# One graph-and-transformer layer on one core: four key-value steps put ahead of the first compares, and the experts' bias sum made one bf16 product of exact parts

## The chip, the cores and the metric

The kernel runs on one core of one Trainium2 chip. The core has TensorE (PE, with its weight loads listed apart as PEld), VectorE (DVE), ScalarE (ACT), GpSimd (POOL), SyncE (SP, which here only issues transfers) and 16 DMA engines. The metric is the device time of one execution in microseconds (us); lower is better.

## The reference, cut to what matters

```python
xn = _layernorm(x, axis=-1)                       # x: 6250 nodes x 256
x = x + _L0_gnn_ref(xn, src, dst, ...) + _L0_mix_ref(xn[None], ...)[0]
x = x + _L0_ffn_ref(_layernorm(x, axis=-1)[None], ...)[0]

# gnn: q = tanh(xn Wq + bq), k = xn Wk + bk (25 columns), softmax over each
#      node's incoming edges (206250, sorted by dst), weighted sum of xn[src]
# mix: linear attention
kv = jnp.einsum('blhd,blhe->bhde', k_phi, v)      # over all 6250 nodes
k_sum = k_phi.sum(axis=1)
# ... then out projection, layernorm, feed-forward 256-1024-256, layernorm
# ffn: router, top 2 of 8 experts
for e in range(E):
    h = jax.nn.gelu(tokens @ w1[e] + b1[e], approximate=False)
    y = h @ w2[e] + b2[e]
    out = out + combine[:, e:e + 1] * y
```

The part `combine[:, e] * b2[e]`, summed over the eight experts, is a product of a 128 x 8 by an 8 x 256 matrix in each block of 128 nodes. The change touches it.

## The kernel before, in words

The nodes are cut into 49 blocks of 128 (`NB`). Each engine runs a program of its own; the engines meet at semaphores only. Nothing is scheduled automatically: the order of each engine's work is written out by hand in tables of stage names (`ORDER`, `AHEAD`, `FIRST`), and `in_order` calls, for each name, the function that the engine has for it.

**First part.** SP loads x; DVE makes the norms; ACT normalizes; PE transposes (L802) and makes queries and keys (L814); SP stores the transposed blocks (`xn_turned`), ACT stores the node table. DVE also works out which tiles of 128 edges belong to which block. POOL stores these ranges, three int32 per partition of 128, with three DMAs into `block_range` (L592 to L594), waits for them, and loads them back as one row into `control` (L596). All engines read `control` before they go on (`further_chunks`). The keys, split into bf16 parts, go to DRAM (`node_keys`) and come back by block into `block_keys`.

**Key-value steps.** `kv_step(i)`, stage names `p0` to `p50` (each `+` in a table is the next), makes key and value products of one block (PE L858, 128 x 512), adds the bias (DVE L1229), copies v and makes exp (ACT L682, L684, L686), finishes phi (DVE L1224) and adds the block to the running sum of k and v (PE L845, two steps later than its product). Their inputs are loaded by SP four steps ahead (L482). From p4 on, ACT issues one load of weights per step (L638). These steps stand in `AHEAD` (the front of block 0) and in `FIRST` (the step of block 0), between the other stages.

**Steps of the blocks.** Step s runs three blocks at once. Front of block s+1: compares that make a one-hot matrix (`e0` to `e5`, DVE L1264), keys of the edges (`k0` to `k5`, PE L868, then DVE L1273, L1274, L1278), segment maxima (`g1` to `g4`: PE L884, L888/L889, L893/L894, L898, with DVE scans between). Aggregation of block s: ACT weights (`w0` to `w8`, L702), PE products (`a0` to `a8`, L914), merge on DVE (`mg`, `mh`). Dense part of block s-1: attention, feed-forward, norms, router (`rt`, DVE to L1510), experts (`h0` to `h3` PE L1028 with ACT gelu L760, `y0` to `y3` PE L935, `s0` to `s3` DVE L1418; the last two pairs one step later still).

**The bias sum.** `cT` transposes the 128 x 8 combine weights on PE (L1047), ACT copies them out (`combine_t`, L731), `cb2` multiplies them by the 8 x 256 bias (L1051, one fp32 product, two instructions in the trace), and DVE adds it (L1523).

**Gathers.** POOL issues one indirect DMA per tile (L606): 36 per block, 1764 in all. The rows have two places, so the gathers of block s wait, in groups of six tiles, until PE has used the rows of block s-2 (`m_weights_used`).

After the key-value steps DVE builds the blocks of k and v (`kv_blocks`, L1234 to L1241); PE's q projection of the first dense step (L970) waits for them.

Of the kernel before, what the change touches and what calls it, by code (L numbers as in the profile page):

```python
# [10 lines left out]
BF16 = mybir.dt.bfloat16  # L11
# [7 lines left out]
P = 128  # L19
# [8 lines left out]
GT = 6  # L28
NG = CH // GT
# [12 lines left out]
EXP = 8  # L42
EPS = 1e-5
D_CHAIN = 57
# [21 lines left out]
           w6 k4 f1a f1b e5 f2a f2 ob f2b n2 n3 a5 a6 a7 k5 f3 a8 w7 w8 xmT g1 lg mg h0 h1 h2 rt g2 mh f4 nx y0 cT  # L66
           f5 g3 s0 h3 cb2 y1 s1 g4""".split()


AHEAD = """br e0 e1 f0 e2 + e3 e4 + e5 f1 k0 f2 + + f3 + k1 f4 + + f5 + k2 + + + k3 + + + k4 + + + k5 + + + g1 + g2 + g3 + g4  # L70
           +""".split()
FIRST = """br e0 e1 w0 w1 a0 w2 e2 + a1 w3 e3 + k0 a2 w4 e4 + e5 + a3 w5 k1 f0 + a4 w6 f1 + k2 a5 w7 f2 + a6 w8 f3 + k3 a7
           f4 + a8 f5 mg + mh + k4 + + + k5 + + + g1 + g2 + g3 + g4 + + + + + + +""".split()
# [41 lines left out]
def graph_block(nc, xpad, src_t, dst_t, dst_n, dst_w, dst_e, rowvec, kvvec, qkvec, colvec, wqk, wq, wkv, wo, w1, w2, rw, ew1, ew2, eb2, out):  # L115
    ctx = ExitStack()
    with ctx:
# [19 lines left out]
        blk_rng = nc.dram_tensor("block_range", (3, P), I32).ap()  # L137
# [45 lines left out]
        ctl = sb("control", [1, 3 * P], I32)  # L183
# [14 lines left out]
        s_eb2 = sb("b_expert2", [EXP, D])  # L198
# [53 lines left out]
        ct = sb("combine_t", [EXP, P])  # L252
# [10 lines left out]
        b_c = b_e  # L263
        b_y = [b_d[0], b_a, b_a, b_d[0]]
# [48 lines left out]
        def graph_signals(tag, places, apart):  # L313
# [37 lines left out]
        d_lg, d_nm, d_re, d_cb, d_ct, d_ctT, d_cb2 = [  # L351
            sig("d_" + n) for n in ("logits_ready", "logit_max_ready", "router_exp_ready", "combine_ready",
# [3 lines left out]
        d_chain = sig("d_dve_chain", D_CHAIN)  # L356
        l_chain = sig("late_experts_chain", 2)
# [25 lines left out]
        def further_chunks(eng, body, after_block, before=lambda: None):  # L383
# [4 lines left out]
            with eng.If(total > 0):  # L388
# [3 lines left out]
                with eng.Fori(0, NB) as b:  # L392
                    more = eng.value_load(ctl[0:1, bass.ds(b + P, 1)], min_val=0, max_val=NT // CH)
# [20 lines left out]
        def _(sp):  # L414
# [99 lines left out]
            def further(k, b, c):  # L514
                load_edges(tile_at(b + 2 * P, c * CH), 2, V)
                spread_dst(b + 2 * P, c * CH, 0, 2, V)
# [40 lines left out]
            further_chunks(sp, further, lambda b: sp.nop(), keys_and_state)  # L557
            spread_dst(0, 0, 0, 0, M)
# [7 lines left out]
            in_order(kv_steps(kv_step), order=AHEAD)  # L566
# [8 lines left out]
        def _(pool):  # L575
# [16 lines left out]
            pool.dma_start(blk_rng[0], coli[:, 0]).then_inc(s_blk_w, 16)  # L592
            pool.dma_start(blk_rng[1], coli[:, 1]).then_inc(s_blk_w, 16)
            pool.dma_start(blk_rng[2], coli[:, 2]).then_inc(s_blk_w, 16)  # L594
# [39 lines left out]
        def _(act):  # L634
# [33 lines left out]
            for j in range(len(PAIRS) + 6):  # L668
# [7 lines left out]
            later = iter(((rv, rowvec.broadcast_to([P, R_END])), (s_wq, wq), (s_wo, wo), (s_w1, w1), (s_w2, w2), (s_rw, rw),  # L676
                          (s_e1, ew1), (s_e2, ew2), (s_eb2, eb2)))

            def kv_step(i):
                if i < NB:  # L680
                    act.wait_ge(f_km[0], at(f_km, i))
                    nc.scalar.activation(vaug[:, i % 2, :, 0:P], kv_ps[i % 2][:, D:2 * D].rearrange("p (c n) -> p c n", c=2),  # L682
# [45 lines left out]
            def dense_parts(b):  # L728
# [26 lines left out]
                def gelu(p):  # L755
# [17 lines left out]
                    "cT": lambda: evac(ct[:, :], b_c[0:EXP, 256:256 + P], d_ct, d_ctT),  # L773
# [18 lines left out]
        def _(pe):  # L792
# [159 lines left out]
            def dense_parts(b, par, h, merged, late):  # L952
# [6 lines left out]
                def p_q():  # L959
                    if b == 0:  # L960
                        pe.wait_ge(s_wload, 16 * 9)

                        pe.wait_ge(s_kvm, 1)
                    else:

                        pe.wait_ge(d_eg[0], at(d_eg, b - 1, 1))
# [7 lines left out]
                def p_att():  # L974
                    pe.wait_ge(d_qphi[0], at(d_qphi, b))
# [67 lines left out]
                def p_ct():  # L1043
                    pe.wait_ge(d_cb[0], at(d_cb, b))
# [37 lines left out]
        def _(dve):  # L1082
# [8 lines left out]
            v.memset(kself[:, :], 0.0)  # L1091
            v.memset(carry[:, :, :], -BIG)
# [30 lines left out]
            v.tensor_scalar(iota_b[:, :], i_up[:, 0:P], -1.0, None, ALU.add)  # L1123
# [463 lines left out]
```

## Time and profile before

| | us |
|---|---|
| median of 3 runs | 2511.68 (2511.28 to 2513.72) |
| the profiled execution, its own time | 2506.32 |
| its span, first to last instruction | 2504.4 |
| TensorE busy | 2383.4 (95%) |
| VectorE, ScalarE, GpSimd busy | 1749.7, 1733.4, 1700.8 |
| mean granted TensorE clock | 0.975 |

A row of the timeline begins with the start in us from the span's start and a duration; `x8` means that eight like instructions were merged; the bracket at the end tells how long the engine was idle before it, and what ended that. A matmul's duration includes a tail that the next one overlaps, so the cost of a PE row is the distance to the start of the next row.

### The profile page before, as it was taken

Reading aid. Unit: us, or ns where it says so; the run is one execution under the profiler, and the core shown is the slowest. Engines: PE = TensorE matmul, PEld = TensorE weight load, DVE = VectorE, ACT = ScalarE, POOL = GpSimd, SP = SyncE. Lnnn points to the kernel's source line nnn. Section 1 sums busy time; section 2 is a strip of 40 time slices with the busy share of each in tenths; the row PEclk is TensorE's granted clock in tenths of the full one; section 3 lists DMA queues with packets and bytes.
Section 4 is the critical chain, followed back from the end, with each engine's and each line's share of the span. In section 5 each row is a group of like instructions: output and inputs, shape, how many; then the busy total and the mean of one; then the engine's idle time right before and its main releaser. Section 6 shows DMA issues by size and latency. Waiting matters only on the chain.

```text
span 2504.4 us, 46711 instructions
## 1 busy us (share of the span) xinstructions
PE 2383.4 (95%) x14755; PEld 2018.7 (81%) x14756; DVE 1749.7 (70%) x5958; ACT 1733.4 (69%) x5570; POOL 1700.8 (68%) x1782
## 2 busy tenths in 40 slices
PE   6589899999999999999999999999999999999997
PEld 6446688888888888888888888888888888888886
DVE  7344577777776777777777777777777677777754
ACT  4256676777777767777777677777776777777762
POOL 1276477777777777777777777777777777777600
PEclk7599999999999999999999999999999999999998
DMA  8885355555555555555555555555565555555500
GB/s 270 221 285 153 101 174 147 153 171 146 164 161 149 175 148 153 171 146 164 160 149 175 147 153 171 146 165 159 150 175 147 154 170 146 164 161 150 144 12 5
DMA packets 180133, 391.70 MB, mean 156 GB/s; under 512 B 57597, under 2 KB 115561, under 8 KB 173097
## 3 DMA queue, kind: packets, MB, share of 16 engines
q0 software_dynamic: 84880, 257.04, 36.7%
q1 hardware_dynamic: 87032, 116.79, 15.2%
q10 hardware_dynamic: 7968, 14.83, 2.0%
q8 instruction: 119, 1.95, 0.3%
q14 instruction: 134, 1.09, 0.1%
HBM read 367.12 MB, written 21.39 MB: 155 GB/s over the span
## 4 chain that ended last, share of the span: by engine, by line
PE 77%; DVE 17%; issue 3%; DMA 2%; ACT 1%; SPq 0%; DVEq 0%; ACTq 0%
PE bank_agg L914 18%; PE bank_d L1028 11%; PE bank_agg L935 8%; PE bank_d L1001 7%; PE bank_d L1008 7%; PE bank_d L935 6%; PE bank_extra L1028 3%; PE bank_d L858 3%; DVE ln_small L1408 3%; PE bank_scores L868 2%; PE bank_d L970 2%; DVE ln_small L1409 2%; DVE ln_small L1397 2%; PE bank_d L990 2%; PE bank_d L977 1%
## 5 line engine op out<-in xcount | busy, mean ns | idle before, releaser
L606 POOL DMA_INDIRECT gathered_rows<-node_table,src_idx x1764 | 1692.4, 959 | 602.3 <-issue 561.5
L914 PE MATMUL bank_agg<-gathered_rows,weights 128*128 128x258 f32 x3528 | 829.6, 385 | 2.9 <-ACT weights L702 2.9
L914 PEld LDWEIGHTS bank_agg<-gathered_rows,weights 128*128 128x128 f32 x3528 | 653.6, 191 | 90.1 <-ACT weights L702 3.7
L713 ACT ACTIVATE far_mask<-iota_b,dst_local_negated 128x128 bf16<-128x128 bf16 x1764 | 540.2, 395 | 22.2 <-DVE dst_local_negated L1257 17.5
L702 ACT ACTIVATE weights<-far_mask,exp_bias 128x128 f32<-128x128 bf16 x1764 | 539.3, 390 | 2.9 <-PE bank_agg L914 2.9
L731 ACT ACTIVATE xn_t<-bank_d 128x256 f32<-128x256 f32 x147 | 56.5, 384 | 377.3 <-PE bank_d L956 377.3
L1028 PE MATMUL bank_d<-xn_t,w_expert 128*128 128x128 f32 x2352 | 288.8, 280 | 0.0
L1028 PEld LDWEIGHTS bank_d<-xn_t,w_expert 128*128 128x128 f32 x2352 | 271.7, 193 | 1.2
L1001 PE MATMUL bank_d<-xn_t,w_ff 128*128 128x128 f32 x1568 | 189.5, 280 | 0.9 <-ACT xn_t L731 0.9
L935 PE MATMUL bank_d<-w_expert,h_ff 128*128 128x256 f32 x784 | 190.1, 385 | 0.0
L1278 DVE TENSOR_REDUCE scores<-score_products 128x6 f32<-128x450 f32 x294 | 182.8, 622 | 10.1
L1001 PEld LDWEIGHTS bank_d<-xn_t,w_ff 128*128 128x128 f32 x1568 | 180.5, 193 | 1.6 <-ACT xn_t L731 1.6
L1274 DVE TENSOR_TENSOR score_products<-bank_scores,gathered_rows 128x450 f32<-128x450 f32 x294 | 180.9, 615 | 0.0
L1008 PE MATMUL bank_d<-w_ff,h_ff 128*128 128x256 f32 x784 | 177.3, 379 | 0.0
L1418 DVE SCALAR_TENSOR_TENSOR block_rows<-bank_agg,router,block_rows 128x256 f32<-128x256 f32 x196 | 94.9, 484 | 107.4 <-PE bank_agg L935 103.9
L746 ACT ACTIVATE h_ff<-bank_d,col_vectors 128x128 f32<-128x128 f32 x392 | 112.0, 368 | 82.4 <-PE bank_d L1001 82.4
L760 ACT ACTIVATE h_ff<-bank_d,col_vectors 128x128 f32<-128x128 f32 x588 | 163.4, 360 | 6.0 <-PE bank_d L1028 5.5
L935 PEld LDWEIGHTS bank_d<-w_expert,h_ff 128*128 128x128 f32 x784 | 144.9, 190 | 21.1
L1008 PEld LDWEIGHTS bank_d<-w_ff,h_ff 128*128 128x128 f32 x784 | 145.2, 190 | 17.7
L1264 DVE TENSOR_SCALAR onehot_t<-onehot_t,node_id 128x768 bf16<-128x768 int16 x294 | 134.4, 472 | 10.0 <-DMA onehot_t<-dst_row 5.0
L868 PEld LDWEIGHTS bank_scores<-block_keys,onehot_t 128*128 128x128 bf16 x1764 | 89.9, 98 | 57.5 <-DMA block_keys<-node_keys 22.8
L868 PE MATMUL bank_scores<-block_keys,onehot_t 128*128 128x78 bf16 x1764 | 102.5, 199 | 24.9 <-DMA block_keys<-node_keys 21.9
(232 smaller groups left out, 3105.1 us busy)
## 6 DMA issues: line engine op xcount, KB each, us to landing
onehot_t<-dst_row SPq DMA_DIRECT2D x49, 1152.0 KB, 7.5
gathered_rows<-node_table,src_idx POOLq DMA_INDIRECT x1764, 2.8
own_rows<-node_table SPq DMA_DIRECT2D x49, 128.5 KB
xn_t_loaded<-xn_turned SPq DMA_DIRECT2D x49, 128.0 KB, 2.8
block_x<-in_xpad SPq DMA_DIRECT2D x49, 128.0 KB
block_x<-node_table SPq DMA_DIRECT2D x49, 128.0 KB
out<-result SPq DMA_DIRECT2D x49, 128.0 KB
block_x<-xn_turned SPq DMA_DIRECT2D x45, 128.0 KB
```

The source lines that it names most:

```text
L606: nc.gpsimd.indirect_dma_start(out=rows[:, par, j, :], out_offset=None, in_=table, in_offset=bass.IndirectOffsetOnAxis(ap=src_i[:, place, ...
L702: ins = nc.scalar.activation(wgt[:, j % (RING * PT), :], farm[:, j, :], ACT.Exp, bias=ebias[:, par, j:j + 1], scale=-BIG)
L713: ins = nc.scalar.activation(farm[:, j, :], iota_b[:, :], ACT.Abs, bias=ndl[:, j:j + 1])
L760: ins = nc.scalar.activation(hex_[p][:, e, m, :], b_h[p][:, (2 * e + m) * P:(2 * e + m + 1) * P], ACT.Gelu, bias=cv[:, c:c + 1])
L868: ins = pe.matmul(b_s[g % 2][:, j * KEYS:(j + 1) * KEYS], onehot[:, par, g * GT + j, :], kcur[:, par, :], start=True, stop=True)
L914: ins = pe.matmul(b_a[:, 0:n], wgt[:, j % (RING * PT), :], rows[:, par, j, 0:n], start=(j == 0), stop=(j == CH - 1))
L935: ins = pe.matmul(b_y[p][:, e * D:(e + 1) * D], hex_[p][:, e, m, :], s_e2[:, 2 * p + e, m, :], start=(m == 0), stop=(m == 1))
L1001: ins = pe.matmul(b_d[1 + half][:, m % 4 * P:(m % 4 + 1) * P], s_w1[:, c, m * P:(m + 1) * P], xt[:, c, :], start=(c == 0), stop=(c == 1))
L1008: ins = pe.matmul(b_d[0][:, 0:D], hff[:, m, :], s_w2[:, m, :], start=(m == 0), stop=(m == FC - 1))
L1028: ins = pe.matmul(b_h[p][:, (2 * e + m) * P:(2 * e + m + 1) * P], s_e1[:, 2 * p + e, c, m * P:(m + 1) * P], xt[:, c, :], start=(c == 0), s ...
L1274: v.tensor_tensor(prod, found[:, :, 0:3 * SM].rearrange("p t (a k) -> p t a k", a=3), rows[:, par, tiles, CQ:CQ + SM].unsqueeze(2).broadca ...
L1278: ins = v.tensor_reduce(score[:, tiles], pflat[:, :].rearrange("p (t k) -> p t k", t=GT), AX.X, ALU.add)
```

## The change

Four things are edited.

1. `AHEAD` begins with four key-value steps, ahead of `br e0 ...`; `FIRST` ends with four fewer. SP issues the loads of steps p0 and p1 ahead of the first two spreads of `dst`.
2. The combine weights are split on DVE into three bf16 parts (new stage `cp` after `rt`, five instructions), written three times each into 96 columns laid out in three strips of 32; the bias is split once into three bf16 parts in 96 rows (`split_b2`, nine DVE instructions ahead of `kv_blocks`). The 96-row product of the two holds all nine products of parts. Transposition and product are bf16. The bias is loaded nine times (17 weight loads instead of 9).
3. The block ranges are stored from 64 partitions instead of 128 (`BLK`).
4. PE's wait for `kv_blocks` moves from `q` to `att`.

```diff
-ORDER = """... h0 h1 h2 rt g2 mh f4 nx y0 cT f5 g3 s0 h3 cb2 y1 s1 g4""".split()
-AHEAD = """br e0 e1 f0 e2 + e3 e4 + e5 f1 k0 f2 + + f3 + k1 ...
+ORDER = """... h0 h1 h2 rt cp g2 mh f4 nx y0 cT f5 g3 s0 h3 cb2 y1 s1 g4""".split()
+AHEAD = """+ + + + br e0 e1 f0 e2 + e3 e4 + e5 f1 k0 f2 + + f3 + k1 ...
...
-            pool.dma_start(blk_rng[0], coli[:, 0]).then_inc(s_blk_w, 16)
+            pool.dma_start(blk_rng[0], coli[0:BLK, 0]).then_inc(s_blk_w, 16)
...
+            for i in range(2):
+                kv_step(i)
             spread_dst(0, 0, 0, 0, M)
             spread_dst(1, 0, 1, 1, M)
...
-                    pe.transpose(b_c[0:EXP, 256:256 + P], rt[:, 1, :], identf[:, :]).then_inc(d_ct[0], 1)
+                    pe.transpose(ct_ps, cparts[:, :], identb[:, :]).then_inc(d_ct[0], 1)
...
-                    pe.matmul(b_c[:, 0:D], ct[:, :], s_eb2[:, :], start=True, stop=True).then_inc(d_cb2[0], 1)
+                    pe.matmul(b_c[:, 0:D], ct[:, :], s_b2p[:, :], start=True, stop=True).then_inc(d_cb2[0], 1)
...
+            def split_b2():
+
+                dve.wait_ge(s_wload, 16 * 17)
+                _, _, link, close = chain_of(dve, b_chain, 0)
+                for i in range(3):
+                    r = slice(32 * i, 32 * i + 3 * EXP)
+                    for _ in range(i):
+                        link(v.tensor_copy(s_b2p[r, :], s_eb2[r, :]))
+                        link(v.tensor_tensor(s_eb2[r, :], s_eb2[r, :], s_b2p[r, :], ALU.subtract))
+                    link(v.tensor_copy(s_b2p[r, :], s_eb2[r, :]))
+                close()
...
+                def combine_parts():
+                    part = [cparts[:, 0:CB].rearrange("p (i r) -> p i r", i=3)[:, :, EXP * a:EXP * (a + 1)] for a in range(3)]
+                    over = lambda t: t.unsqueeze(1).broadcast_to([P, 3, EXP])
+                    dve.wait_ge(d_cb[0], at(d_cb, b))
+                    link(v.tensor_copy(part[0], over(rt[:, 1, :])))
+                    link(v.tensor_tensor(rt[:, 2, :], rt[:, 1, :], part[0][:, 0, :], ALU.subtract))
+                    link(v.tensor_copy(part[1], over(rt[:, 2, :])))
+                    link(v.tensor_tensor(rt[:, 2, :], rt[:, 2, :], part[1][:, 0, :], ALU.subtract))
+                    v.tensor_copy(part[2], over(rt[:, 2, :])).then_inc(d_cp[0], 1)
```

PE at the beginning of the front of block 0, before: L858 are key-value products, L868 the first keys, L845 the sums of k and v.

```order
L858 MATMUL bank_d<-block_rows,block_x 128x512 x4
L868 MATMUL bank_scores<-block_keys,onehot_t 128x78 x6
L845 MATMUL bank_d<-v_and_one,xn_t 128x129 x2
L858 MATMUL bank_d<-block_rows,block_x 128x512 x2
L845 MATMUL bank_d<-v_and_one,q_min 128x129 x2
```

The same place in the changed kernel, where these lines are L870, L880 and L857.

```order
L870 MATMUL bank_d<-block_rows,block_x 128x512 x4
L857 MATMUL bank_d<-v_and_one,xn_t 128x129 x2
L870 MATMUL bank_d<-block_rows,block_x 128x512 x2
L857 MATMUL bank_d<-v_and_one,q_min 128x129 x2
L870 MATMUL bank_d<-block_rows,block_x 128x512 x2
L857 MATMUL bank_d<-v_and_one,xn_t 128x129 x2
L870 MATMUL bank_d<-block_rows,block_x 128x512 x2
L857 MATMUL bank_d<-v_and_one,q_min 128x129 x2
L870 MATMUL bank_d<-block_rows,block_x 128x512 x2
L880 MATMUL bank_scores<-block_keys,onehot_t 128x78 x6
```

Six key-value products and four sums stand ahead of the first keys, where two products stood.

DVE in the step of a middle block, before: the end of the router (L1510), then the scans of `g2` and the merge `mh`.

```order
L1509 TENSOR_SCALAR router<-iota,router_small,router 128x8
L1510 TENSOR_TENSOR router<-router 128x8
L1296 SCALAR_TENSOR_TENSOR carry_rows<-tile_of_one_segment,bank_max 1x36
L1297 SCALAR_TENSOR_TENSOR carry_rows<-tile_of_one_segment,bank_max 1x36
L1335 SCALAR_TENSOR_TENSOR aggregate<-own_rows,softmax_cols,bank_agg 128x257
```

The same place in the changed kernel (L1540 was L1510, L1326 was L1296).

```order
L1539 TENSOR_SCALAR router<-iota,router_small,router 128x8
L1540 TENSOR_TENSOR router<-router 128x8
L1547 CAST combine_parts<-router 128x3x8
L1548 TENSOR_TENSOR router<-router,combine_parts 128x8
L1549 CAST combine_parts<-router 128x3x8
L1550 TENSOR_TENSOR router<-router,combine_parts 128x8
L1551 CAST combine_parts<-router 128x3x8
L1326 SCALAR_TENSOR_TENSOR carry_rows<-tile_of_one_segment,bank_max 1x36
L1327 SCALAR_TENSOR_TENSOR carry_rows<-tile_of_one_segment,bank_max 1x36
L1365 SCALAR_TENSOR_TENSOR aggregate<-own_rows,softmax_cols,bank_agg 128x257
```

Five small instructions stand between the router and the scans. On PE nothing moves in a block's step: the transposition (L1059, before L1047) and the product (L1063, before L1051) keep their places with other shapes and types.

## Rows read from the trace of the kernel before

**Rows 1.** The page: busy time of each engine, and the chain's shares.

```profile
PE 2383.4 (95%) x14755; PEld 2018.7 (81%) x14756; DVE 1749.7 (70%) x5958; ACT 1733.4 (69%) x5570; POOL 1700.8 (68%) x1782
...
PE 77%; DVE 17%; issue 3%; DMA 2%; ACT 1%; SPq 0%; DVEq 0%; ACTq 0%
```

**Rows 2.** Timeline of PE in two block steps, twenty steps apart.

```profile
310.26 0.69 PE L1051 MATMUL bank_extra<-b_expert,combine_t 8*128 8x256 f32 x2
...
1207.69 0.37 PE L868 MATMUL bank_scores<-block_keys,onehot_t 128*128 128x78 bf16 x6
1207.89 1.98 PE L914 MATMUL bank_agg<-gathered_rows,weights 128*128 128x258 f32 x8
...
1218.61 0.27 PE L1047 MATMUL bank_extra<-ident_f,router 128*8 128x128 f32 x1
1218.82 0.17 PE L893 MATMUL bank_max<-ident_f,carry_rows 1*36 1x1 f32 x1
...
1218.95 2.05 PE L1028 MATMUL bank_d<-xn_t,w_expert 128*128 128x128 f32 x16
1220.93 0.69 PE L1051 MATMUL bank_extra<-b_expert,combine_t 8*128 8x256 f32 x2
1221.55 1.99 PE L935 MATMUL bank_agg<-w_expert,h_ff 128*128 128x256 f32 x8
```

**Rows 3.** Timeline of the weight loads (PEld), the load behind L1051.

```profile
1221.55 1.59 PEld L935 LDWEIGHTS bank_agg<-w_expert,h_ff 128*128 128x128 f32 x8 [0.33 <-issue]
```

**Rows 4.** Timeline of DVE in the same step: router, then `g2`.

```profile
1213.92 0.17 DVE L1507 CAST router_small<-router_idx 128x2 f32<-128x2 uint32 x1
...
1216.96 0.22 DVE L1296 TENSOR_TENSOR_SCAN carry_rows<-tile_of_one_segment,bank_max 1x36 f32<-1x36 f32 x1 [2.14 <-PE bank_max L889]
```

**Rows 5.** Timeline of ACT in the same step: the phi of the next dense block.

```profile
1224.86 0.63 ACT L737 ACTIVATE q_min<-bank_d,bq_negated 128x128 f32<-128x128 f32 x2 [0.83 <-PE bank_d L970]
```

**Rows 6.** Timeline of POOL: first gathers of blocks 3 and 4.

```profile
277.91 0.94 POOL L606 DMA_INDIRECT gathered_rows<-node_table,src_idx  x1 [38.69 <-PE bank_agg L914]
...
323.42 0.94 POOL L606 DMA_INDIRECT gathered_rows<-node_table,src_idx  x1 [0.51 <-issue]
```

**Rows 7.** The gathers' line, ns min/median/max, and their waits: total, times, longest.

```profile
L606 POOL DMA_INDIRECT gathered_rows<-node_table,src_idx x1764: 941/947/1232, 101.3 to 2371.1; - x196
...
DMA to landing us min/median/max: 2.7/2.8/7.5
...
POOL gathered_rows L606 <- issue: 561.5, 1762, 24.0
```

**Rows 8.** Timeline of DVE in step 1: the fifth group of scores (`k4`), then `n2`.

```profile
286.42 0.18 DVE L1273 TENSOR_REDUCE start_scores<-bank_scores 128x6 f32<-128x18 f32 x1
...
292.08 0.42 DVE L1479 TENSOR_TENSOR block_rows<-bank_d,block_rows 128x256 f32<-128x256 f32 x1 [2.38 <-PE bank_d L1008]
```

**Rows 9.** DMA issues of the first 150 us: KB each, us to landing.

```profile
block_range<-range_cols_i POOLq DMA_DIRECT2D x3, 0.5 KB, 10.8
```

**Rows 10.** Busy time by stretch: us, PE, PEld, DVE, ACT, POOL, granted clock, DMA share, GB/s.

```profile
60.00:66.00 6.00, 6.00 (x31) 6.00 (x31) 0.31 (x2) 3.92 (x8) 0.00 (x0) 0.50 0.96 32
```

**Rows 11.** Timeline of PE from the first part to the end of the key-value steps.

```profile
78.63 1.95 PE L814 MATMUL bank_d<-forward_max,block_x 128*128 128x50 f32 x8 [4.74 <-ACT block_x L658]
...
119.92 0.57 PE L868 MATMUL bank_scores<-block_keys,onehot_t 128*128 128x78 bf16 x6 [21.94 <-DMA block_keys<-node_keys]
...
121.29 3.20 PE L858 MATMUL bank_d<-block_rows,block_x 128*128 128x512 f32 x4
...
254.07 0.71 PE L845 MATMUL bank_d<-v_and_one,xn_t 128*128 128x129 f32 x4
...
258.65 0.71 PE L845 MATMUL bank_d<-v_and_one,xn_t 128*128 128x129 f32 x4
```

**Rows 12.** Timeline of DVE: the first stage `br`, and the first `qphi` behind `kv_blocks`.

```profile
108.03 0.29 DVE L1249 TENSOR_TENSOR segment_breaks<-dst_windows 36x129 f32<-36x129 int32 x1 [5.60 <-issue]
...
270.17 0.61 DVE L1443 SCALAR_TENSOR_TENSOR q_min<-bank_d,bq_plus,q_min 128x128 f32<-128x128 f32 x2 [2.33 <-ACT q_min L741]
```

More of the change, by code:

```diff
@@ L28 @@
 GT = 6
+BLK = 64
 NG = CH // GT
@@ L42 @@
 EXP = 8
+CB = 96
 EPS = 1e-5
-D_CHAIN = 57
+D_CHAIN = 61
 M_CHAIN = 9
@@ L136, in graph_block @@
         tile_rng = nc.dram_tensor("tile_range", (2, NT), F32).ap()
-        blk_rng = nc.dram_tensor("block_range", (3, P), I32).ap()
+        blk_rng = nc.dram_tensor("block_range", (3, BLK), I32).ap()
         rows = sb("gathered_rows", [P, 2, CH, ROW])
@@ L197, in graph_block @@
         s_e2 = sb("w_expert2", [P, EXP, 2, D])
-        s_eb2 = sb("b_expert2", [EXP, D])
+        s_eb2 = sb("b_expert2", [CB, D])
+        s_b2p = sb("b_expert2_parts", [CB, D], BF16)
+        cparts = sb("combine_parts", [P, CB], BF16)
+        identb = sb("ident_b", [P, P], BF16)
         rv = sb("row_vectors", [P, R_END])
@@ L350, in graph_block @@
                                           ("xm_transposed", 1), ("xm_t_ready", 1))]
[L351 to L352 removed]
+        d_lg, d_nm, d_re, d_cb, d_cp, d_ct, d_ctT, d_cb2 = [
+            sig("d_" + n) for n in ("logits_ready", "logit_max_ready", "router_exp_ready", "combine_ready", "combine_parts_ready",
                                     "combine_transposed", "combine_t_ready", "combine_b2_ready")]
@@ L392, in further_chunks @@
                 with eng.Fori(0, NB) as b:
-                    more = eng.value_load(ctl[0:1, bass.ds(b + P, 1)], min_val=0, max_val=NT // CH)
+                    more = eng.value_load(ctl[0:1, bass.ds(b + BLK, 1)], min_val=0, max_val=NT // CH)
                     with eng.If(more > 0):
@@ L565, in _ @@
                 load_xt(s, s)
-            in_order(kv_steps(kv_step), order=AHEAD)
+            in_order(kv_steps(kv_step), order=[stage for stage in AHEAD if stage not in ("p0", "p1")])
             for s in range(NB):
@@ L676, in _ @@
             later = iter(((rv, rowvec.broadcast_to([P, R_END])), (s_wq, wq), (s_wo, wo), (s_w1, w1), (s_w2, w2), (s_rw, rw),
-                          (s_e1, ew1), (s_e2, ew2), (s_eb2, eb2)))
+                          (s_e1, ew1), (s_e2, ew2),
+                          *((s_eb2[32 * i + EXP * j:32 * i + EXP * (j + 1), :], eb2) for i in range(3) for j in range(3))))
             def kv_step(i):
@@ L681, in kv_step @@
                     act.wait_ge(f_km[0], at(f_km, i))
+                    if i == 0:
+                        act.wait_ge(f_xs[1], 16 * len(range(1, len(PAIRS), 4)))
                     nc.scalar.activation(vaug[:, i % 2, :, 0:P], kv_ps[i % 2][:, D:2 * D].rearrange("p (c n) -> p c n", c=2),
@@ L1123, in _ @@
             v.tensor_scalar(iota_b[:, :], i_up[:, 0:P], -1.0, None, ALU.add)
+            v.tensor_copy(identb[:, :], identf[:, :])
             v.tensor_scalar(iota8[:, :], i_up[:, 0:EXP], -1.0, None, ALU.add)
@@ L1228, in kv_step @@
                         dve.wait_ge(s_kvload, 16 * 3)
+                        dve.wait_ge(f_xs[0], 16 * len(range(0, len(PAIRS), 4)))
                     v.tensor_tensor(kb[i % 2], kv_ps[i % 2][:, 0:D], f_bk[:, :], ALU.add).then_inc(f_km[0], 1)
+            def split_b2():
[8 more added lines that the diff above has]
+                close()
             def kv_blocks():
+                split_b2()
                 dve.wait_ge(f_acc[0], at(f_acc, NB - 1))
@@ L1526, in dense_parts @@
                 parts.update({"qphi": q_phi, "att": attention, "o": norm_1, "ob": beside_ff, "n2": norm_2, "n3": norm_3, "nx": add_normed, "lg": logits,
-                              "rt": router, "cb2": add_b2})
+                              "rt": router, "cp": combine_parts, "cb2": add_b2})
                 return parts
```

33 lines of the change are left out of this document (19 added, 14 removed).

## Prediction

> **What bounds the kernel now.** I read the page first. TensorE is busy for 95% of the span, and the chain that ended last runs through it for 77%, through VectorE for 17% [rows 1]. Next I read PE's timeline over one block step. L1051 begins at 310.26 in step 2 and at 1220.93 twenty steps later, so a step takes 910.67 / 20 = 45.53 us [rows 2]. PE stands still in it only shortly, so time taken off PE's own queue comes off the step, unless something else then becomes late.
>
> The third view is POOL's timeline, and it matters more than its 68% busy share tells. A gather takes 0.95 us, and between two of them lie (561.5 - 24.0) / 1761 = 0.31 us of issue [rows 7]. Thirty-six of them fill a step: from the first gather of block 3 to that of block 4 are 323.42 - 277.91 = 45.51 us, and ahead of the latter POOL was idle for 0.51 instead of 0.31 us [rows 6]. So POOL waits for PE only 0.20 us per step, and its own pace is about 45.3 us. Two engines run at nearly one pace, with PE ahead as the slower one.
>
> **The product and the transposition.** On PE, L1051 costs the distance to the next row, 1221.55 - 1220.93 = 0.62 us [rows 2]. The new product has 256 columns in bf16. The nearest bf16 row is L868: six products of 78 columns from 1207.69 to 1207.89, 0.20 / 468 = 0.43 ns per column [rows 2], so 0.11 us. That saves 0.51 us. The old product works on 8 rows of the array only, and the weight load behind it began after 0.33 us of waiting [rows 3]. If a product on 96 rows still has that wait behind it, the saving is 0.62 - 0.11 - 0.33 = 0.18 us. This is the lower bound. I take 0.51, because the bf16 products of L868 on 128 rows are followed by fp32 products without a wait in their distance.
>
> The Trainium skill (TensorEngine Tiling (Array Packing), section Key Properties) says that a change of tiling mode drains TensorE, while changing only the tile does not. The trace agrees as far as it goes, with the 0.33 us behind the 8-row product [rows 3]. By that rule a product on 96 rows needs no other mode than its neighbours, and the sum would be the upper case; without the rule it lies anywhere between the two.
>
> The transposition (L1047) of 128 columns in fp32 costs about what one of the sixteen 128-column instructions of L1028 costs, 1.98 / 16 = 0.12 us [rows 2]; at 0.43 ns per column it is 0.055. It saves 0.05 us (0 to 0.12). What stays is the way into the small transpositions of `g3` behind it. Both together: 0.56 us a block (0.23 to 0.74), and 49 blocks give 27.4 us (11 to 36).
>
> **What the DVE split costs.** Five instructions of 8 or 24 columns stand ahead of `g2`, the merge and what follows. The nearest row is a cast at 0.17 us [rows 4], and with the chain between them I count 0.2 each, 1.0 us. DVE waits 2.14 us for PE just there [rows 4], so this is hidden; without that cover it would cost up to 1.0 us a step, 49 us. The split would have to take over 0.43 us per instruction to come out of its cover. The transposition itself waits for it, but stands behind `y0` on PE, some 2 us after DVE has it. ACT's copy out has 128 columns as before. ACT's chain from there to the next phi has 0.83 us of idle time ahead of L737 [rows 5]; a saving of 0.56 fits in it, and 0.27 us remain for whatever a copy on 96 partitions costs more. In the last block the saving counts too.
>
> **What POOL allows.** If PE's step falls to 44.97 us and POOL keeps 45.3, POOL falls back by 0.35 us a step, and over the 45 steps from block 3 to block 48 by 16 us. Is there room? Block 3's gathers begin at 277.91 [rows 6]; tile 29, the last of the group that `k4` needs, is issued 29 x 1.26 = 36.5 us later and lands within 3.8 us of that, at 318.2 [rows 7]. `k4` reads it one step after the row at 286.42, at 331.95 [rows 8]: 13.7 us of room. Behind it DVE has 2.38 us idle ahead of `n2` [rows 8]. So POOL can fall back by 16 us before PE feels it, which is just what happens in the last step. The cap on the loop is 46 x 0.20 + 16 = 25 us from these blocks and 1.7 us from the other three. I take 26.5 us for the loop.
>
> **The first part.** The three stores of `block_range` carry 0.5 KB each and take 10.8 us to land [rows 9]. While they are out, from 60 to 66 us, the DMA engines are busy for 0.96 of the time and move 32 GB/s [rows 10]; ACT waits for buffers, and PE stands still for 4.74 us before 78.63 [rows 11]. With half the elements I expect the stall to go. It is worth 0 (if other stores cause it) to 4.74; I take 4, since the low rate stands where these stores stand.
>
> **The four steps.** PE idles 21.94 us before the first keys at 119.92 [rows 11]. A key-value step costs (258.65 - 254.07) / 2 = 2.29 us at the end of `FIRST` [rows 11], so four fewer there give 9.2 us. In return the first keys move back: DVE reaches its first stage at 108.03 [rows 12], four steps of 2.3 to 3.2 us (the latter a product at the low clock [rows 11]) take it to 117 to 121, compares and the first mask about 2 more, so the keys come near 123 instead of 119.92. Against these 3 us stands the slow first product, 3.20 instead of about 1.8 us, which moves into the gap. ACT's masks, hidden before, cost about 1. Net 6.5 us, between 1 and 10. SP's two loads ahead of the spreads delay these by about 1 us, less than the slip already counted.
>
> **Splitting the bias.** Nine instructions of 256 columns at 0.42 us, as L1479 has [rows 8], are 3.8 us ahead of `kv_blocks`. The first `qphi` behind it waited 2.33 us for ACT [rows 12], and with the wait moved from `q` to `att` PE's `q` and ACT's part come earlier. I charge 1 us (0 to 2). The eight extra loads are 8 KB each; with `cp`'s two clears and one copy at the start I count nothing, since DVE waits for x there; uncovered they cost under 1 us.
>
> **The sum.** 26.5 + 4 + 6.5 - 1 = 36 us. The profiled execution took 2506.3 us around a span of 2504.4, so the changed one takes 2470. The median of the runs lies 5.4 above it: 2475.7. What a measurement can tell from no change is about 0.2%, 5 us.
>
> **Rivals.**
> - *The wait behind the narrow product stays.* For it: only fp32 rows show what follows small shapes. Against it: 96 rows is wider than any shape with a wait. The loop gives 11 us, the rest 9.5: 2491. Chance 0.10.
> - *Another engine takes the place of PE in the loop*: ACT's 0.83 us ahead of L737 is eaten by a longer copy, or gathers become the bound soon. The loop gives 0 to 15: about 2495. Chance 0.09.
> - *The first part gives nothing*, the transfers stall it wherever it begins, and only the loop gains: 2485. Chance 0.08.
> - *Slower: gathers held up by DVE.* One gather took 1.232 us where the median is 0.947 [rows 7], so something can hold one up by 0.285. If each of the five new instructions did that, POOL's step would be 45.3 + 1.4 = 46.7 us. POOL has 16 us of room, so 46 x (46.7 - 45.53) - 16 = 38 us are lost against 9.5 won: 2540. It decides above 46.1 us, 0.16 per instruction. Against it: the router's small instructions stand at the same place beside gathers of median length. Chance 0.04. The Trainium skill (SBUF — State Buffer, section 🔬 SBUF: two separate sides) says that while VectorE runs a two-port mode, which an fp32 `tensor_copy` within SBUF starts, GpSimd cannot write descriptors; three of the five are such copies, if small ones.
> - *The forecast*, 2462 to 2484: chance 0.69.
>
> The range 2462 to 2497 holds these but the slower one and the worst of the second. Faster by over 0.2%: 0.93; within: 0.03; slower: 0.04.
>
> **What would show it.** PE's rows: product to the next row about 0.11 us, the step 45.0 us; DVE's wait before the scans of `g2` near 1.1 instead of 2.14; gathers without the 0.51, and `k4` of the last blocks just in time. No 4.74 us stall of PE near 78, first keys near 119 in absolute time (123 less the 4 won), and `q` of block 0 near 257 instead of 266.9. I am wrong if the weight load behind the new product still waits 0.33 us, if POOL's gathers lengthen, or if key-value products wait longer for their loads because the weights' transfers now begin earlier.

## The result, and the profile after

The changed kernel takes 2495.98 us (median of 4 runs, 2492.83 to 2496.68) against 2512.7 for the kernel before, run beside it. The ratio is 0.9933, with a 95% interval of 0.9921 to 0.9945. The direction was right, but the gain is 16.7 us where the forecast said 36. The profiled execution took 2492.83 us around a span of 2491.0; the one of before had taken 2506.3 around 2504.4, so the two traces differ by 13.4 us.

First the page of the changed kernel: busy time and the chain that ended last, which answer to [rows 1].

```profile
PE 2354.6 (95%) x14706; PEld 2006.2 (81%) x14707; DVE 1784.4 (72%) x6215; ACT 1734.9 (70%) x5570; POOL 1714.0 (69%) x1782
...
POOL 47%; PE 27%; issue 16%; DVE 7%; DMA 2%; ACT 1%; DVEq 0%; POOLq 0%; ACTq 0%
```

The busy shares look as before. The chain doesn't: it ran through PE for 77%, and now through POOL for 47%, with 16% of "issue", which is the time between two gathers. Another engine sets the end.

PE's timeline in the middle of a block step of the changed kernel (start, duration, line, tiles), which answers to [rows 2, 3]:

```profile
1198.76 0.22 PE L1059 MATMUL bank_extra<-ident_b,combine_parts 128*96 128x128 bf16 x1
1198.91 0.17 PE L905 MATMUL bank_max<-ident_f,carry_rows 1*36 1x1 f32 x1
...
1199.04 2.05 PE L1040 MATMUL bank_d<-xn_t,w_expert 128*128 128x128 f32 x16
1200.92 0.28 PE L1063 MATMUL bank_extra<-b_expert_parts,combine_t 96*128 96x256 bf16 x1
1201.04 0.60 PE L947 MATMUL bank_agg<-w_expert,h_ff 128*128 128x256 f32 x2
```

From the bf16 product to the next row are 1201.04 - 1200.92 = 0.12 us, as forecast (0.11, and 0.62 before). The transposition costs 0.15 instead of 0.21, and the sixteen instructions of L1040 behind the small transpositions 1.88 instead of 1.98. On PE the change does what it says, and a little more. The weight load behind the product, which answers to [rows 3], no longer waits:

```profile
1200.93 1.60 PEld L947 LDWEIGHTS bank_agg<-w_expert,h_ff 128*128 128x128 f32 x8
```

The same product, L1063, in four steps: two neighbours early, two neighbours in the middle of the span.

```profile
344.36 0.28 PE L1063 MATMUL bank_extra<-b_expert_parts,combine_t 96*128 96x256 bf16 x1
...
389.16 0.28 PE L1063 MATMUL bank_extra<-b_expert_parts,combine_t 96*128 96x256 bf16 x1
...
1246.62 0.28 PE L1063 MATMUL bank_extra<-b_expert_parts,combine_t 96*128 96x256 bf16 x1
```

Early a step takes 389.16 - 344.36 = 44.80 us, 0.7 less than the 45.53 before. From 1200.92 to 1246.62 it takes 45.70 us, more than before. Counted over the trace, the first fourteen steps take 44.7 to 44.8 us but for one of 45.2, and nearly all of the next 32 take 45.7.

What ends each late step shows on DVE: first the row of one late step, then the sum over the span in the waits (us in total, times, longest). `L1303` is the first instruction of `k0` to `k5`; here it is that of `k4`.

```profile
1179.46 0.18 DVE L1303 TENSOR_REDUCE start_scores<-bank_scores 128x6 f32<-128x18 f32 x1 [3.22 <-DMA gathered_rows<-node_table,src_idx]
```

```profile
DVE start_scores L1303 <- DMA gathered_rows<-node_table,src_idx: 108.4, 36, 4.1
...
DVE carry_rows L1326 <- PE bank_max L901: 43.8, 47, 2.6
```

DVE waits for gathered rows 108.4 us in all. Its wait ahead of the scans of `g2`, which hides the five new instructions, shrank to 43.8 / 47 = 0.93 us (2.14 in [rows 4]); the five take 0.17 to 0.21 us each and are hidden, as forecast. The wait ends as the rows land: from block 17 on, `k4` starts 2.9 to 3.4 us after the gather of tile 29, the last that it reads, was issued (3.9 in the last block).

POOL's timeline of the changed kernel: block 3's first gather, and two gathers 36 places apart in the middle.

```profile
267.41 0.94 POOL L614 DMA_INDIRECT gathered_rows<-node_table,src_idx  x1 [31.30 <-PE bank_agg L926]
...
1199.25 0.95 POOL L614 DMA_INDIRECT gathered_rows<-node_table,src_idx  x1 [0.30 <-issue]
...
1244.94 0.94 POOL L614 DMA_INDIRECT gathered_rows<-node_table,src_idx  x1 [0.30 <-issue]
```

After 267.41 POOL never rests: every gather follows the one before it by the 0.30 us of issue. It needs 1244.94 - 1199.25 = 45.69 us for a block. A table of three stretches says the same for all engines (busy us and instructions of PE, PEld, DVE, ACT, POOL; granted clock, DMA share, GB/s):

```profile
300.00:800.00 500.00, 491.35 (x3181) 427.36 (x3180) 380.13 (x1337) 374.81 (x1220) 380.60 (x392) 1.00 0.55 158
1200.00:1700.00 500.00, 483.88 (x3130) 418.63 (x3130) 373.91 (x1315) 365.03 (x1189) 379.96 (x395) 1.00 0.55 158
1700.00:2200.00 500.00, 484.16 (x3124) 418.66 (x3125) 374.81 (x1313) 365.93 (x1193) 379.96 (x395) 1.00 0.55 158
```

PE falls from 491 busy us in 500 to 484 once the room is used up; POOL is at 380 throughout; clock and DMA don't move.

Last the end of the key-value steps, with the split of the bias: its first and last row on DVE, and PE's first product behind it.

```profile
251.09 0.27 DVE L1257 CAST b_expert_parts<-b_expert 24x256 bf16<-24x256 f32 x1
...
254.02 0.28 DVE L1257 CAST b_expert_parts<-b_expert 24x256 bf16<-24x256 f32 x1
```

```profile
258.99 0.56 PE L989 MATMUL bank_d<-kv_blocks,q_min 128*128 128x132 f32 x1 [6.16 <-DVE q_min L1473]
```

The nine instructions take 3.2 us, and PE's `att` behind them waits 6.16 us.

### The profile page after: what moved, and what is told of

Same layout as the page of the kernel before. It is cut to its first block, busy times and chain, and to the rows that moved or that the text cites. A ratio compares the mean times of both kernels' runs of the same rounds, so it can differ in the third digit from the quotient of the medians.

```text
span 2491.0 us, 46881 instructions
## 1 busy us (share of the span) xinstructions
PE 2354.6 (95%) x14706; PEld 2006.2 (81%) x14707; DVE 1784.4 (72%) x6215; ACT 1734.9 (70%) x5570; POOL 1714.0 (69%) x1782
## 4 chain that ended last, share of the span: by engine, by line
POOL 47%; PE 27%; issue 16%; DVE 7%; DMA 2%; ACT 1%; DVEq 0%; POOLq 0%; ACTq 0%
POOL gathered_rows L614 47%; PE bank_agg L926 6%; PE bank_d L1040 4%; PE bank_d L870 3%; PE bank_d L1013 2%; PE bank_agg L947 2%; PE bank_d L1020 2%; PE bank_d L947 1%; PE bank_d L826 1%; PE bank_extra L1040 1%; PE bank_d L857 1%; DVE ln_small L1438 1%; PE bank_scores L880 1%; DVE block_rows L1448 1%; DMA xn_turned<-block_x 1%
## 5 line engine op out<-in xcount | busy, mean ns | idle before, releaser
L1040 PE MATMUL bank_d<-xn_t,w_expert 128*128 128x128 f32 x2352 | 290.8, 281 | 0.0
L1040 PEld LDWEIGHTS bank_d<-xn_t,w_expert 128*128 128x128 f32 x2352 | 273.6, 194 | 1.1
L1303 DVE TENSOR_REDUCE start_scores<-bank_scores 128x6 f32<-128x18 f32 x294 | 50.0, 170 | 113.9 <-DMA gathered_rows<-node_table,src_idx 108.4
L1294 DVE TENSOR_SCALAR onehot_t<-onehot_t,node_id 128x768 bf16<-128x768 int16 x294 | 122.7, 431 | 5.1
L880 PEld LDWEIGHTS bank_scores<-block_keys,onehot_t 128*128 128x128 bf16 x1764 | 90.1, 98 | 35.9 <-issue 13.7
```

Of the source, the lines that this page charges most:

```text
L1040: ins = pe.matmul(b_h[p][:, (2 * e + m) * P:(2 * e + m + 1) * P], s_e1[:, 2 * p + e, c, m * P:(m + 1) * P], xt[:, c, :], start=(c == 0), s ...
L1294: v.tensor_scalar(onehot[:, par, g * GT:(g + 1) * GT, :].rearrange("p a b -> p (a b)"), spread[par][:, g * GT * P:(g + 1) * GT * P], node, ...
```

## The experiments

Theory 1, formed from these rows: the stream of gathers on POOL became the bound, and what holds it up is not the new work on DVE. The rivals: the five new DVE instructions give back what the product saved (2), or the landing of rows or DVE itself is the bound (3). Ratios are to the kernel before, run on the same chip.

**Each part alone.** The kernel before with the product part only:

```diff
+ CB = 96, BLK = 64; parts, bf16 transposition, bf16 product, split_b2, "cp" behind "rt"
  (AHEAD and FIRST stay as before; SP's order and the wait for s_kvm stay)
```

> The kernel before with the product part alone (parts, bf16 transposition and product; split of the bias at the end of the key-value sums; block ranges of 64 entries, since the parts don't fit beside 128), and no step moved ahead. Theory 1 (the stream of row gathers on POOL is the bound from about block 14 on): PE's step is 0.75 us shorter only while DVE still finds the gathered rows ready, 17.2 us of room used up; then 45.7 us a step against 45.5 before. Room won 14, given back 32 x 0.17 + 12 x 0.5 us by the gathers' slower pace, split 3 us: net -3 to -6 us, ratio 0.998 to 1.0. Forecast on record (POOL keeps a 45.3 us pace): -25 us or so, ratio 0.990. Rival 2 (the five DVE instructions cost what the product gives): steps of 45.7 us from the second on, not only from the 14th, and slower than before by 0 to 10 us.

Measured: 2511.27 us (11 runs), ratio 0.999 (0.9981 to 0.9999). Its steps begin at 44.7 and nearly all stand at 45.7 us from the twentieth on. This run also carries the shorter stores of the block ranges and the split of the bias. Together they give 0.3 to 4.8 us, where the forecast counted 26.5 + 4 - 1 = 29.5 for these three terms. Two of its stretches:

```profile
300.00:800.00 500.00, 491.89 (x3186) 428.27 (x3185) 381.28 (x1345) 372.31 (x1214) 380.53 (x393) 1.00 0.55 157
1200.00:1700.00 500.00, 483.30 (x3120) 418.35 (x3119) 374.05 (x1314) 363.71 (x1185) 379.91 (x395) 1.00 0.55 158
```

And with the first part only:

```diff
+ AHEAD = "+ + + + br e0 ...", BLK = 64, SP's first two loads ahead of the spreads, s_kvm waited for in p_att
  (product, transposition and bias stay fp32; no split, no "cp")
```

> The kernel before with the first part alone: four key-value steps ahead of the first compares, 64 entries of block ranges, the wait for the key-value sums moved; the bias product and its router weights stay fp32. Theory 1: PE and POOL step together at 45.5 us as before, so what the start gives stays to the end: 14 to 15 us (the 11.3 us by which the second block's dense work begins earlier in the changed kernel, plus 3.3 us for the split that is not there), ratio 0.9943. If the forecast's split of the gain were right: 9.5 us of it or less, ratio 0.996.

Measured: 2501.1 us, ratio 0.9948 (0.9935 to 0.9962), 13 us less than before. Nearly all its steps take 45.5 us. So three quarters of the whole gain come from the part that was forecast at a quarter.

**The five DVE instructions taken out.**

```diff
 def combine_parts():
+    if not (isinstance(b, int) and b == 0):
+        for _ in range(4):
+            link(dve.nop())
+        dve.nop().then_inc(d_cp[0], 1)
+        return
```

> The changed kernel, where the five DVE instructions that make the parts of the router weights are left out from the second block of dense work on (the product then takes the first block's parts, so the output's bias sum is that of other rows). PE's work is that of the changed kernel. Theory 1: the gathers are held up by other DVE instructions than these five, so steps of 45.6 to 45.8 us from block 15 on stay, and the time within 3 us of the changed kernel (ratio 0.992 to 0.9945). Rival 2 (the new DVE instructions hold up the gathers or DVE): steps back at 45.3 to 45.5, 8 to 17 us less than the changed kernel, ratio 0.987 to 0.990.

Measured: 2496.39 us, ratio 0.9931 (0.9918 to 0.9945), the same as the changed kernel. The group of the first instruction of `k0` to `k5` on its page (busy, mean ns | idle before it):

```profile
L1303 DVE TENSOR_REDUCE start_scores<-bank_scores 128x6 f32<-128x18 f32 x294 | 50.0, 170 | 111.1 <-DMA gathered_rows<-node_table,src_idx 106.3
```

It waits as long for the rows without the five as with them. The changed kernel's own trace says the same: 78 gathers overlap one of the five, and none of these takes over 0.96 us. Rival 2 is out.

**One gather less, after and before.**

```diff
-for j in range(g * GT, (g + 1) * GT):
+for j in range(g * GT, (g + 1) * GT - (free is not None and g == NG - 1)):
  (DVE waits for one landing less in the last group)
```

> The changed kernel, where from the third block on 35 of the 36 row gathers are issued (the last tile keeps the rows of an earlier block: it leaves out the messages of a few edges in the rare block that fills 36 tiles). All other work is there. Theory 1 (POOL's gathers are the bound): POOL's need falls by about 1.27 us a step to 44.4, PE's 44.8 us step is then the bound in every step, 32 x 0.9 = 29 us less than the changed kernel and the last steps' difference: ratio 0.979 to 0.983. Rival 3 (DVE or the rows' landing is the bound, POOL only waits with them): at most 5 us less than the changed kernel, ratio over 0.991.

Measured: 2463.99 us, ratio 0.9803 (0.979 to 0.9816). 1.25 us less on POOL per block give 32 us less than the changed kernel. But for two of 45.1, the steps take 44.7 to 44.8 us up to the last two; the chain is PE's again, and POOL rests a little ahead of a block's first gather:

```profile
PE 75%; DVE 19%; issue 3%; DMA 2%; ACT 1%; DVEq 0%; ACTq 0%
```

```profile
1211.35 0.95 POOL L614 DMA_INDIRECT gathered_rows<-node_table,src_idx  x1 [0.52 <-issue]
```

> The kernel before, where from the third block on 35 of 36 row gathers are issued (it leaves out the messages of a few edges in the rare block that fills 36 tiles). Theory 1: before, PE is the bound and POOL just keeps up, so the steps stay at 45.5 us and the time within 3 us of before (ratio 0.999 to 1.001). If POOL had been the bound there too, the steps would fall to 44.4 or to PE's own pace, and 10 us or more would go. Beside the changed kernel with 35 gathers (ratio 0.9803), this gives what both parts of the change are worth where POOL has room: 12 us for the first part and 36 us less than that for the product.

Measured: 2509.79 us, ratio 0.9995 (0.9984 to 1.0007). The same edit is worth nothing in the kernel before. There POOL turns it into rest:

```profile
1189.30 0.94 POOL L606 DMA_INDIRECT gathered_rows<-node_table,src_idx  x1 [1.76 <-PE bank_agg L914]
```

So the bound did change from PE to POOL. Rival 3 allowed at most 5 us for the first of these runs. The landing of a gather hasn't changed either (median 2.8 us in [rows 7]); this is its row among the DMA issues on the changed kernel's page:

```profile
gathered_rows<-node_table,src_idx POOLq DMA_INDIRECT x1764, 2.8
```

Rival 3 is out. The two runs together tell what the change is worth where POOL has room: 0.9803 / 0.9995 = 0.981, some 48 us. With 13 of them from the first part, the product's part is worth about 35.

**A small copy for the last gather, no branch.**

```diff
 gather_chunk(par, par, M, None if first else free)     # 35 gathers
+if not first:
+    pool.dma_start(spare[0:1, s:s + 1], blk_rng[0:1, 0:1]).then_inc(M["gat"][par][NG - 1], 16)
```

> The changed kernel, where from the third block on the last of the 36 gathers is a copy of 4 bytes (it leaves out the messages of a few edges in the rare block that fills 36 tiles), with no branch: the same number of transfers is issued and waited for. Theory 1: POOL's step falls by the difference of 0.945 and about 0.53 us, from 45.7 to 45.3 us, room then lasts to about block 30 and the rest goes at 45.3: 15 to 20 us less than the changed kernel, ratio 0.985 to 0.988. If what is paid is the number of transfers and not POOL's time, no change from 0.9933.

Measured: 2467.98 us, ratio 0.9831 (0.9817 to 0.9844). That is 28 us less than the changed kernel, more than the 15 to 20 expected. The copy takes 565 ns and, unlike a gather, no 0.30 us of issue stands ahead of it:

```profile
L621 POOL DMA_DIRECT2D spare<-block_range x47 | 26.5, 565 | 0.1
```

The number of transfers is the same as in the changed kernel, so their number is not what is paid. The bytes of one gather in 36 go too, but the other gathers land after 2.8 us as before; what changed for the rest of the kernel is POOL's time. This run also has fewer lengthened gathers, 3.3 a block of over 0.98 us where the changed kernel has 4.9.

**The split spread out.**

```diff
 def kv_step(i):
+    if 32 <= i < 42:
+        if i == 32:
+            dve.wait_ge(s_wload, 16 * 17)
+        next(splits)       # one instruction of split_b2 each
 def kv_blocks():
-    split_b2()
```

> The changed kernel, where the nine DVE instructions that split the bias stand one by one at key-value steps 32 to 40 and no longer in a chain ahead of the key-value sums' last step. In the changed kernel the third block's gathers waited 31.3 us for the second block's first aggregation, which stands behind that chain. So the 3.25 us of the chain come off PE's and POOL's start both: 3 us less than the changed kernel (ratio 0.991 to 0.9935), though POOL stays the bound. If the front of DVE has no room for them, or the wait is another, no change (0.993 to 0.994).

Measured: 2495.16 us, ratio 0.9931 (0.9912 to 0.995). The step from the first block's `q` to the second's takes 47.0 us in its profile and in that of the last experiment below, which spreads the split too. With the chain in place it takes 49.9 in the changed kernel's profile and 48.4, 48.4 and 48.7 in three others. So the step itself is 1.4 to 3 us shorter, but where `q` of the first block begins differs by 5 us and more between profiles, and the medians of the whole time differ by 0.8 us within an interval of 5 to either side. Whether the chain costs its 3 us of the whole time stays open.

**What lengthens a gather.** A kernel of its own, with ten stretches of 24 gathers beside one kind of DVE instruction each:

```diff
+v.tensor_tensor(dst[:, i, :], src_a[:, :], src_b[:, :], ALU.mult)           # "two"; ten such kinds
+nc.gpsimd.indirect_dma_start(out=rows[0:m, j, :], in_=table, in_offset=...)  # 24 beside each
```

> Not the reference's work: ten stretches of 24 row gathers (128 rows of 284 values; 64 and 16 rows in the last two), each beside one kind of DVE instruction without a pause. Theory 1: alone 0.945 us each with 0.30 between; beside DVE instructions with two SBUF inputs longer (up to one DVE instruction's time, here 0.5 to 0.6 us, is waited for by each), beside the compare of packed int16 too; beside one with a PSUM input, a reduction and the f32 one-input kinds unchanged. Rival: any busy DVE lengthens a gather alike, or none does and the long ones in the kernel have another cause (DMA rings, landings).

The stretches in order: DVE idle; two SBUF inputs; one f32 input; one PSUM and one SBUF input; `scalar_tensor_tensor` on two SBUF inputs; the compare of packed int16; a reduction; a cast to bf16; then 64 and 16 rows a gather with DVE idle. Busy us of DVE and POOL (instructions):

```profile
4.00:35.00 31.00, 0.00 (x0) 22.87 (x24) 1.00 0.93 305
36.00:73.00 37.00, 24.82 (x46) 28.12 (x24) 1.00 0.34 93
74.00:107.00 33.00, 29.86 (x90) 24.57 (x24) 1.00 0.38 103
108.00:139.00 31.00, 24.63 (x46) 22.69 (x24) 1.00 0.40 108
140.00:196.00 56.00, 27.77 (x46) 43.41 (x24) 1.00 0.23 61
197.00:229.00 32.00, 21.92 (x66) 23.85 (x24) 1.00 0.38 105
231.00:262.00 31.00, 23.88 (x46) 22.69 (x24) 1.00 0.41 111
263.00:296.00 33.00, 29.89 (x90) 24.57 (x24) 1.00 0.37 103
297.00:327.00 30.00, 0.00 (x0) 21.61 (x24) 1.00 0.23 56
328.00:357.00 29.00, 0.00 (x0) 20.15 (x24) 1.00 0.08 15
```

Divided by 24, the gathers take 0.95 us beside an idle DVE, 1.17 in the second stretch, 1.02 beside one f32 input or the cast, 0.99 beside the compare, and 0.945 beside PSUM reads and reductions. But most streams ended ahead of their 24 gathers, and the gathers behind a stream take 0.95 us again. Beside the stream itself they took 1.30 or 1.31 us with two SBUF inputs (15 of 16), 1.03 with one f32 input and with the cast, 1.02 with the compare, and 0.945 with PSUM reads and reductions. Three of those beside two SBUF inputs:

```profile
41.55 1.31 POOL L91 DMA_INDIRECT rows<-in_table,ix  x1 [0.30 <-issue]
43.17 1.30 POOL L91 DMA_INDIRECT rows<-in_table,ix  x1 [0.30 <-issue]
44.78 1.31 POOL L91 DMA_INDIRECT rows<-in_table,ix  x1 [0.30 <-issue]
```

The expectation held for two inputs, the compare, PSUM and the reduction, and missed the f32 one-input kinds, which lengthen gathers too. The kernel was run once. The Trainium skill (SBUF — State Buffer, section 🔬 SBUF: two separate sides) says that a DVE instruction with two SBUF inputs excludes a GpSimd one that reads SBUF until it is over; the 1.31 against 0.945 agrees. In the changed kernel a gather that begins while a compare is in progress can be long as well. POOL first, then DVE:

```profile
1207.99 1.09 POOL L614 DMA_INDIRECT gathered_rows<-node_table,src_idx  x1 [0.30 <-issue]
1209.39 1.07 POOL L614 DMA_INDIRECT gathered_rows<-node_table,src_idx  x1 [0.30 <-issue]
```

```profile
1207.86 0.41 DVE L1294 TENSOR_SCALAR onehot_t<-onehot_t,node_id 128x768 bf16<-128x768 int16 x1
1209.21 0.42 DVE L1294 TENSOR_SCALAR onehot_t<-onehot_t,node_id 128x768 bf16<-128x768 int16 x1
```

Counted over blocks 3 to 48, all 225 gathers of over 0.98 us began while DVE was at work: 87 in a compare, 125 in an instruction with two SBUF inputs, and 13 in the merge L1365, right ahead of one (L1520). Before there were 184, 48 of them in compares, and again none beside an idle DVE. But the same instruction doesn't always lengthen a gather. Of those that began in L1434, which has two SBUF inputs, 49 of 75 were long; before, where the line is L1404, none of 42. So the kind of the instruction alone doesn't decide; when the gather starts within it matters too.

**A kernel that computes all and beats both.** POOL reads how many tiles a block's edges fill and skips the last two gathers where they hold none of them:

```diff
+full = pool.value_load(ctl[0:1, 3 * BLK + s:3 * BLK + s + 1], min_val=0, max_val=NT)
+with pool.If(full > CH - last):
     for j in range(CH - last, CH):
         one(par, place, G, g, j)
+with pool.Else():
+    for j in range(CH - last, CH):
+        pool.dma_start(spare[...], blk_rng[0:1, 0:1]).then_inc(G["gat"][place][g], 16)
```

> The changed kernel with the bias split spread over key-value steps and one thing more: POOL reads how many tiles a block's edges fill, and where that is 34 or fewer (44 of the 49 blocks of these inputs) it issues two copies of 4 bytes in place of the last two gathers. All of the reference is computed. A small copy took POOL 0.52 to 0.58 us in the changed kernel's trace where a gather takes 0.945. Theory 1 (POOL is the bound, every 0.1 us of its step counts until PE's 44.74 us is reached): two copies give 2 x 0.4 = 0.8 us, less the load of the number and the branch, which no trace here shows. If these cost under 0.3 us together, 20 us less than the changed kernel (ratio 0.985); if they cost 0.8 us or more, no gain or slower than it. If POOL is not the bound: no change in either case.

Measured: 2471.46 us, ratio 0.9844 (0.9831 to 0.9857): 39 us less than before and 22 to 25 less than the changed kernel (by the ratios and by the medians). It also spreads the split and stores four ranges of 49 entries. Its POOL timeline at the end of a block:

```profile
1213.41 0.95 POOL L612 DMA_INDIRECT gathered_rows<-node_table,src_idx  x1 [0.30 <-issue]
1214.36 1.10 POOL L631 DMA_DIRECT2D spare<-block_range  x2
1216.14 1.01 POOL L612 DMA_INDIRECT gathered_rows<-node_table,src_idx  x1 [0.67 <-issue]
```

The two copies follow the gather without a pause, and 0.67 us instead of 0.30 stand ahead of the next block's first gather. That is so up to about block 24; in the later blocks 0.30 stand there again. So load and branch cost POOL at most 0.4 us a step at first, and later nothing that shows. From the last gather's end to the next one's start are 1216.14 - 1214.36 = 1.78 us; two gathers with their issue would be 2 x 1.25 + 0.30 = 2.80. One microsecond a step is enough to bring the steps to 44.8 us and the chain back to PE (71%).

## Why the prediction was wrong

*The product and the transposition*: right in mechanism, too low in size. 0.50 us on the product and 0.06 on the transposition are there. Two more terms of 0.10 us each were not forecast: the sixteen instructions behind the small transpositions take 1.88 instead of 1.98 us, and the eight behind the product 1.83 instead of 1.93 up to the next row. The steps that PE sets take 44.77 instead of 45.53 us, 0.76 less where 0.56 were forecast. Over 48 blocks that is 36 us, which agrees with the 35 of the runs with 35 gathers. No weight load waits 0.33 us behind the new product, so the first rival is out; the rule of the Trainium skill on tiling modes (TensorEngine Tiling (Array Packing), section Key Properties) pointed to this case, and the trace agrees with its 0.12 us. Rows and type changed together, though, so no run tells which of the two took the wait away.

*The DVE split*: right. The five instructions are hidden, and leaving them out changes nothing that the runs can tell.

*What POOL allows* is the step that failed. It said that POOL's own pace is about 45.3 us whatever PE does, and that the cap on the loop lay at 25 us. The room was judged well: 13.7 us forecast, and in the trace the gathers' issue came nearer to `k4` by 13.5 us from block 3 on until DVE began to wait. The pace was not. The working took the 0.51 us ahead of block 4's first gather [rows 6] for every step's; of the 44 blocks behind that one only three have it, and the others have 0.30 and no rest. It could be read from the kernel before that nothing was to spare: the gathers' group on its page has a mean of 959 ns, where the working went by the median, 947.

```profile
L606 POOL DMA_INDIRECT gathered_rows<-node_table,src_idx x1764 | 1692.4, 959 | 602.3 <-issue 561.5
```

With the 0.305 us of issue [rows 7], 36 gathers need 36 x (0.959 + 0.305) = 45.5 us, which is PE's step.

More than that, the working took the pace for a constant of POOL. Before, the 36 gathers need 45.5 us; where one gather is left out, 35 need 44.0 (POOL rests 1.76 us instead of 0.30), which with one gather more would be the forecast's 45.3. In the changed kernel they need 46.0 on average in blocks 3 to 13 and 45.7 later. In the changed kernel with 35 gathers, where POOL isn't the bound, they need 44.5 and not 44.0. The difference lies in lengthened gathers: those of over 0.98 us are 4.9 a block in the changed kernel, 4.0 before. So the 13.5 us of room went in a dozen steps at over 1.2 us each, instead of lasting over 45 steps at 0.35. After that each step is 0.17 us longer than before, not 0.2 shorter. The first gathers of block 48, before and after, close the sum with those of block 3 (277.91 and 267.41):

```profile
2326.89 0.95 POOL L606 DMA_INDIRECT gathered_rows<-node_table,src_idx  x1 [0.31 <-issue]
```

```profile
2328.15 0.95 POOL L614 DMA_INDIRECT gathered_rows<-node_table,src_idx  x1 [0.30 <-issue]
```

POOL took 2048.98 us for these 45 blocks before and 2060.74 after, 11.8 us more. That eats nearly all of the 13.5. In all, between the second block's `q` and that of the last, the loop gained 2.5 us (2138.0 to 2135.5), not 26.5.

The rival that came true is *another engine takes the place of PE*, at its lower half, with the price it named, 0 to 15 us for the loop. It got 0.09, though the prediction itself held that two engines run at nearly one pace. The measured 2495.98 us lies inside the range, just within the slow end, but only because this rival's price was let into it; the sum's 36 us and its mechanism for the loop didn't come true. The rival *gathers held up by DVE* had a true mechanism and the wrong culprits: casts of 24 columns do nothing that can be measured. The Trainium skill's rule on copies within SBUF (SBUF — State Buffer, section 🔬 SBUF: two separate sides) shows in the kernel of its own, where casts of 450 columns without a pause made a gather 1.03 us long, but not with these.

*The first part*: forecast 4 + 6.5 = 10.5 us without the split of the bias; the experiment, which has no split, gave 13 (9.5 to 16), so the sum of these two terms stands within the error. Singly they are less sure. POOL's wait for the stores of `block_range` was 18.5 and 17.2 us in two profiles with 128 entries and 15.0 to 17.2 in seven with 64, so the shorter stores gave some 1 to 2 us, not 4, and of PE's stall of 4.74 us near 78, which was to go, 2.56 are left. The first keys came at 120.16 instead of 119.92, so absolutely where they were, and not 1 us earlier. `q` of block 0 began at 251.8, before the 257 forecast, but at 256 to 262 in five other profiles with the same start, and at 259.5 with the first part alone: one profile tells this term to no better than 5 us. *The split of the bias* was forecast at 1 us; the chain takes 3.2 on DVE, and what it costs of the whole time stays open.

What stays open is also why more gathers are held up in the changed kernel. It isn't the five instructions, and not the shorter step as such: the three runs whose steps take 44.8 us to the end have 3.3, 4.3 and 6.7 long gathers a block. They have different numbers of gathers and copies, so their gathers meet DVE's instructions at other moments. That it is this meeting fits the count above and the kernel of its own, but no run moved the phase between the two engines by itself.

## What to carry to other kernels

An engine at 69% busy can be the next bound: add the time between its instructions, by their mean and not the median, and look whether it ever rests. Its pace, measured while another engine leads, is no constant; take away one of its instructions before and after the change, and the two ratios tell both who sets the step and what the change is worth. When two engines run within 1% of each other, shorten both or expect no more than the room between them.

## What the runs showed of the hardware that was not expected

A gather costs POOL nearly the same for any number of rows: 0.95 us for 128 (22.87 / 24), 0.90 for 64 (21.61 / 24), 0.84 for 16 (20.15 / 24). Fewer rows save little; fewer gathers save time. A plain copy of 4 bytes takes 0.55 to 0.57 us, with no 0.30 us of issue ahead of it.

One gather beside `scalar_tensor_tensor` instructions on two SBUF inputs without a pause lasted until that stream was over:

```profile
148.39 20.69 POOL L91 DMA_INDIRECT rows<-in_table,ix  x1 [0.30 <-issue]
```

The stream ended at 168.3 us, the gather at 169.08, so it waited through some thirty instructions of 0.60 us; the gathers ahead of it took up to 1.45 us. Beside the `tensor_tensor` stream none took over 1.31. It happened once, in one run.
